# A four-layer graph network on one core: scores, token banks and normalisation in the attention layer

## The chip, the cores and the metric

The kernel runs on one core of one Trainium2 chip. The metric is the device time of one execution in microseconds (us). A core has five engines that run their own instruction streams and meet at semaphores: TensorE (PE in the profile; its weight loads are PEld), VectorE (DVE), ScalarE (ACT), GpSimd (POOL) and SyncE (SP, which issues DMAs here).

## What is computed

64 graphs of 128 nodes with 256 features go through four layers. Each layer normalises its input, applies a relu, and adds its result to the input. The layers are a graph attention, a graph convolution, a gated graph network of three steps, and a masked attention with 8 heads of 32 features. The change touches the last one:

```python
h = jnp.maximum(_layernorm(x, axis=-1), 0.0)
x = x + _L3_gnn_ref(h, adj, ...)

q = (x @ Wq + bq).reshape(b, n, H, HD)
k = (x @ Wk + bk).reshape(b, n, H, HD)
v = (x @ Wv + bv).reshape(b, n, H, HD)
scores = jnp.einsum('bqhd,bkhd->bhqk', q, k) / jnp.sqrt(jnp.float32(HD))
scores = scores + (1.0 - adj)[None, None, :, :] * -1000000000.0
attn = jax.nn.softmax(scores, axis=-1)
out = jnp.einsum('bhqk,bkhd->bqhd', attn, v).reshape(b, n, d)
return out @ Wo + bo
```

## The kernel before

The residual stream `x_stream` (64 graphs x 256 features, nodes on the 128 partitions) stays on the chip through all four layers. The last layer, `layer3` (line 1249), runs over 16 groups `g` of four graphs. A group has two turns, `e` = 0 and 1; a turn `U = 2g + e` handles two graphs, 16 pairs of graph and head, in four row groups `r` of 32 partitions (`HR` = 4, one head of 32 features each). Two turns of group 0 stand ahead of the loop, the loop runs over groups 1 to 13 with two turns each, and the last two groups stand behind it.

Each engine's stream is written out by hand, in the order of its `turn` function; there is no scheduler. An engine works off its instructions in that order, and a `wait_ge` holds up all that stand behind it on the same engine.

TensorE (`turn`, line 1407): transposes the softmax numerators of row groups 0 and 1 (`probabilities`, line 1358), computes the scores of the coming turn (`scores`, line 1336), transposes row groups 2 and 3, projects the outputs of the turn before (`project_outputs`, 1370), multiplies probabilities by values (`attend`, 1382), and transposes the widened reciprocals of the softmax sums (`spread_totals`, 1398). Then turn 0 computes queries and keys of the next group (line 860), and turn 1 its values (line 869) and the transposed tokens of the group after it (`turn_tokens`, line 1306, matmuls at line 1314).

PSUM has eight banks: four score banks `pS[0..3]`, one per row group, which also take queries, keys and values; two transposition banks `pT`; `pO` for the attention's result; and `pW` for the output projection. The transposed tokens go to `pS[2]` and `pS[3]` (`token_banks`, line 1300). The scores of the next turn, which is a turn `e` = 1, overwrite them, and so wait until both halves (`k` = 0 and 1, 128 features each) were read: by ScalarE as `hT_hi` (line 1438) and by VectorE as `hT_lo`, the remainder (line 1553). Projections are computed as three fp32r products of such high and low parts.

VectorE (`turn`, line 1589): adds the mask to the scores (`mask`, 1556), takes row maxima (`maxima`, 1562), adds the projected outputs to `x_stream` (`add_outputs`, 1583), normalises the tokens of the group after next in turn 0 (`norm`, line 1542), scales outputs (`scale_outputs`, 1575), sums the exponentials and inverts the sums (`totals`, 1566), and in turn 1 computes `hT_lo`. GpSimd subtracts the maxima (line 1513), makes the outputs' low part and adds the bias. ScalarE (`turn`, line 1482) copies transposes out of PSUM, widens the inverted sums, takes exponentials (line 1464) and evacuates queries, keys, values, outputs and `hT_hi`. SyncE stores the result.

Of the kernel before, what the change touches and what calls it, by code (L numbers as in the profile page):

```python
# [14 lines left out]
F32 = mybir.dt.float32  # L15
# [6 lines left out]
GB = 4  # L22
# [1226 lines left out]
def layer3(nc, c, att, out):  # L1249
# [8 lines left out]
    with ExitStack() as ctx:  # L1258
# [40 lines left out]

        def token_banks(g):  # L1300

            return pT if isinstance(g, int) and g == 1 else pS[2:]

        @block.tensor
        def _(pe):
            def turn_tokens(g):

                pe.wait_ge(normed, g * GB + GB)
                banks = token_banks(g)
                for k in range(C):  # L1310
                    if banks is not pT:
                        pe.wait_ge(masked, (2 * g - 2) * HR + 3 + k)
                    for b in range(GB):
                        last = pe.transpose(banks[k][:, b * N:b * N + N], xn[:, b, k * 128:k * 128 + 128], c.ident[:])
                    last.then_inc(t_ready, 1)
# [20 lines left out]
            def scores(g, e):  # L1336

                U = 2 * g + e
                pe.wait_ge(qT_ready, g * C + C)
                pe.wait_ge(kT_ready, g * C + C)  # L1340
                if e:
                    pe.wait_ge(v_taken, g * 2 + 2)
                    if exists(g + 1):
                        pe.wait_ge(hT_hi_ready, (g + 1) * C + C)
                        pe.wait_ge(hT_lo_ready, (g + 1) * C + C)
                for first in (0, 2):
                    need(pe, masked, (U - 1) * HR + first + 2)
                    for b in range(UB):
                        for k in range(C):
                            for r in (first, first + 1):  # L1350
                                cols = slice((e * UB + b) * N, (e * UB + b) * N + N)
                                at = (b * C + k) * N
                                last = pe.matmul(pS[r][:, at:at + N], qT[r * HD:r * HD + HD, k, cols],  # L1353
                                                 kT[r * HD:r * HD + HD, k, cols], start=True, stop=True)
                                if b * C + k == M - 1:
                                    last.then_inc(s_ready, 1)

            def probabilities(U, p, heads):

# [47 lines left out]
            def turn(g, e):  # L1407
                U = 2 * g + e
                nxt = coming(g, e)
                probabilities(U, e, (0, 1))  # L1410
                if nxt:
                    scores(*nxt)
                probabilities(U, e, (2, 3))
                if not isinstance(g, int) or U > 0:
                    project_outputs(U - 1)
                attend(g, e)
                spread_totals(U)
                if e == 0 and exists(g + 1):
# [14 lines left out]
        def _(act):  # L1433
            def take_tokens(g):
                banks = token_banks(g)
                for k in range(C):
                    act.wait_ge(t_ready, g * C + k + 1)
                    act.activation(hT[0][:, k, :], banks[k][:], ACT.Relu).then_inc(hT_hi_ready, 1)

            def take_queries(g):  # L1440
                for k in range(C):
# [40 lines left out]
            def turn(g, e):  # L1482
                U = 2 * g + e
                nxt = coming(g, e)
                take_probabilities(U)
                widen_totals(U)
                if nxt:
                    exponentials(U + 1, 1 - e, range(3))
                take_spread(U)
                if nxt:  # L1490
                    exponentials(U + 1, 1 - e, (3,))
                if e == 0 and exists(g + 1):
                    take_queries(g + 1)
                elif exists(g + 1):
                    take_values(g + 1, 0)
                take_outputs(U)
                if e == 0 and exists(g + 1):
                    take_keys(g + 1)
                elif exists(g + 1):
                    take_values(g + 1, 1)  # L1500
                    if exists(g + 2):
                        take_tokens(g + 2)

            take_tokens(1)
            exponentials(0, 0, range(HR))
            over_turns(act, turn)
# [32 lines left out]

        @block.vector  # L1540
        def _(dve):
            def norm(g):
                need(dve, t_ready, g * C)
                for b in range(GB):
                    i = g * GB + b
                    dve.tensor_scalar(xn[:, b, :], flat(c.x[:, bass.ds(i, 1), :]), c.rstd[:, bass.ds(i, 1)],  # L1546
                                      c.nmr[:, bass.ds(i, 1)], ALU.mult, ALU.add).then_inc(normed, 1)

            def take_tokens(g):
                banks = token_banks(g)  # L1550
                for k in range(C):
                    dve.wait_ge(hT_hi_ready, g * C + k + 1)
                    dve.scalar_tensor_tensor(hT[1][:, k, :], banks[k][:], 0.0, hT[0][:, k, :].bitcast(F32),  # L1553
                                             ALU.max, ALU.subtract).then_inc(hT_lo_ready, 1)

            def mask(U, r):
                dve.wait_ge(s_ready, U * HR + r + 1)
# [8 lines left out]
            def totals(U, p):  # L1566

                for r in range(HR):
                    dve.wait_ge(prob_ready, U * HR + r + 1)
                    dve.tensor_reduce(total[:, r], prob[p][:, r], AX.X, ALU.add).then_inc(total_ready, 1)  # L1570
                dve.wait_ge(total_ready, U * HR + HR)
                need(dve, wide_ready, U)
                dve.reciprocal(rtotal[:], total[:]).then_inc(rtotal_ready, 1)
# [38 lines left out]
            norm(1)  # L1612
            mask(0, 0)
            mask(0, 1)
            maxima(0, 0)
            maxima(0, 1)
            mask(0, 2)
            mask(0, 3)
            maxima(0, 2)
            maxima(0, 3)  # L1620
            take_tokens(1)
            totals(0, 0)
            over_turns(dve, turn)
            add_outputs(2 * G - 1, (2 * G - 1) * UB, G - 1)

# [53 lines left out]
```

## Time and profile before

| | |
|---|---|
| median of three runs | 1555.08 us (1551.8 to 1559.36) |
| the profiled execution's own time | 1555.22 us |
| its span, first to last instruction | 1553.1 us |
| granted TensorE clock, mean over the span | 0.970 |
| busy: TensorE, VectorE, ScalarE, GpSimd | 1451.7, 1110.9, 946.5, 467.1 us |
| TensorE's weight loads, busy | 1220.8 us |
| first scores of the last layer | at 1115.78 us |

Busy time is an engine's share of the span with an instruction at work; matmuls are pipelined, so a busy TensorE is not one at its peak. The clock is the share of full speed that the chip grants TensorE. The timeline view merges equal instructions that follow one another: its rows give start, time taken, engine, line, operation, output and inputs, and how many (x8); in brackets stands the idle time before and who ended it. One float32 matmul of the scores or of `attend` is two instructions there (x32 for 16 calls); a transpose is one. The stretches view gives the busy time of each engine between two points.

### The profile page before, as it was taken

How to read it: one execution, taken by the hardware profiler on the slowest of the kernel's cores; microseconds unless marked ns; L12 is line 12 of the kernel's file. 1: busy time of each engine (PE TensorE's matmuls, PEld its weight loads, DVE VectorE, ACT ScalarE, POOL GpSimd, SP SyncE). 2: the span in 40 equal slices, each digit the busy share in tenths (PEclk: the TensorE clock that was granted, in tenths of full speed). 3: DMA queues.
4: the chain of work that ended last, by engine and by line, in shares of the span. 5: the costliest groups of instructions: out<-in, count | busy, mean ns of one | idle time of the engine just before them, and what ended most of it. 6: DMA issues, size and time to landing. Idle time of an engine off the chain costs nothing. (4 is left out here: it accounts for less than half of the span.)

```text
span 1553.1 us, 27770 instructions
## 1 busy us (share of the span) xinstructions
PE 1451.7 (93%) x9561; PEld 1220.8 (79%) x9561; DVE 1110.9 (72%) x2077; ACT 946.5 (61%) x1766; POOL 467.1 (30%) x494
## 2 busy tenths in 40 slices
PE   4999879999999999999999999999899898989886
PEld 3666679888888888888888888888678787878876
DVE  3899989665766667567666675675778787778775
ACT  4888867555656555555665665565456665666655
POOL 2699968300100001001000010000245454544544
PEclk9999979999999999999999999999889999999999
DMA  9000000000000000000000000000000000000000
GB/s 310 17 0 0 0 1 0 1 1 0 1 1 0 0 0 0 0 0 0 0 0 0 0 0 0 0 1 0 1 15 21 14 20 20 20 20 20 20 21 28
DMA packets 23086, 21.63 MB, mean 14 GB/s; under 512 B 3328, under 2 KB 22144, under 8 KB 23040
## 3 DMA queue, kind: packets, MB, share of 16 engines
q1 hardware_dynamic: 23040, 21.05, 4.2%
q8 instruction: 25, 0.41, 0.1%
q14 instruction: 21, 0.17, 0.0%
HBM read 12.66 MB, written 8.39 MB: 14 GB/s over the span
## 5 line engine op out<-in xcount | busy, mean ns | idle before, releaser
L197 POOL TENSOR_TENSOR l_ve<-l_mv,eps 128x4 f32<-128x4 f32 x32 | 6.5, 203 | 787.8 <-DVE l_mv L189 787.8
L1513 POOL TENSOR_TENSOR l_logit<-l_logit,l_top 128x512 f32<-128x512 f32 x128 | 131.3, 1047 | 149.3 <-DVE l_top L1564 149.3
L1177 DVE TENSOR_TENSOR l_aT_lo<-l_pT,l_aT_hi 128x512 fp32r<-128x512 f32 x94 | 63.6, 690 | 130.7 <-ACT l_aT_hi L1092 130.7
L1464 ACT ACTIVATE l_prob<-l_logit 128x512 f32<-128x512 f32 x128 | 79.5, 629 | 74.9 <-POOL l_logit L1513 74.7
L1458 ACT ACTIVATE l_probT<-l_pT 128x512 f32<-128x512 f32 x128 | 71.3, 603 | 82.6 <-PE l_pT L1367 82.5
L1185 DVE TENSOR_TENSOR l_d<-l_hv,l_hT 128x1024 f32<-128x1024 f32 x48 | 59.0, 1228 | 77.2 <-ACT l_hv L1100 76.4
L1559 DVE TENSOR_TENSOR l_logit<-l_pS,mask 128x512 f32<-128x512 f32 x128 | 84.6, 684 | 38.7 <-PE l_pS L1353 38.7
L1100 ACT ACTIVATE l_hv<-l_pH,bh 128x512 f32<-128x512 f32 x96 | 66.2, 689 | 71.1 <-PE l_pH L959 71.1
L1353 PE MATMUL l_pS<-l_kT,l_qT 32*128 32x128 f32 x1024 | 61.1, 301 | 44.5 <-DVE l_hT_lo L1553 40.7
L1106 ACT ACTIVATE l_hT_hi<-l_hT 128x512 fp32r<-128x512 f32 x64 | 39.6, 634 | 103.2 <-DVE l_hT L1193 103.2
L1092 ACT ACTIVATE l_aT_hi<-l_pT 128x512 fp32r<-128x512 f32 x94 | 54.2, 592 | 67.9 <-PE l_pT L999 67.9
L1353 PEld LDWEIGHTS l_pS<-l_kT,l_qT 32*128 32x128 f32 x1024 | 54.7, 201 | 50.6 <-issue 50.6
L999 PEld LDWEIGHTS l_pT<-adjT,l_nat 128*128 128x128 f32 x752 | 90.4, 191 | 5.1
L999 PE MATMUL l_pT<-adjT,l_nat 128*128 128x128 f32 x752 | 91.5, 275 | 0.0
L1367 PE MATMUL l_pT<-ident,l_prob 128*128 128x128 f32 x512 | 79.7, 306 | 7.6 <-DVE l_hT_lo L1553 4.0
L1126 ACT ACTIVATE l_r<-l_pR,br 128x512 f32<-128x512 f32 x96 | 62.0, 679 | 37.3 <-PE l_pR L959 35.2
L1214 DVE TENSOR_TENSOR l_rh<-l_r,l_hT 128x512 f32<-128x512 f32 x96 | 63.2, 686 | 25.4 <-ACT l_r L1126 25.4
L1564 DVE TENSOR_REDUCE l_top<-l_logit 128x4 f32<-128x512 f32 x128 | 81.2, 676 | 0.0
L959 PE MATMUL l_pR<-l_hT_hi,u3T_hi 128*128 128x512 f32 x192 | 76.3, 397 | 3.7 <-PEq L702 3.7
L959 PE MATMUL l_pH<-l_rh_hi,u5T_hi 128*128 128x512 f32 x192 | 79.7, 415 | 0.0
L1220 DVE TENSOR_TENSOR l_rh_lo<-l_rh,l_rh_hi 128x512 fp32r<-128x512 f32 x96 | 61.9, 687 | 24.8 <-ACT l_rh_hi L1132 24.8
L959 PE MATMUL l_pH<-l_aT_hi,w5T_hi 128*128 128x512 f32 x192 | 79.6, 415 | 0.0
(255 smaller groups left out, 4662.8 us busy)
## 6 DMA issues: line engine op xcount, KB each, us to landing
x_stream<-in_x SPq DMA_DIRECT2D x16, 512.0 KB, 8.5
out<-x_stream SPq DMA_DIRECT2D x32, 256.0 KB, 2.1
l_raw_w<-in_L_gnn_w_w SPq DMA_DIRECT2D x3, 512.0 KB, 8.1
l_raw_u<-in_L_gnn_u_w SPq DMA_DIRECT2D x2, 256.0 KB, 8.6
a_bc<-in_L_gnn_a SPq DMA_DIRECT2D x1, 256.0 KB, 3.9
W<-in_L_gnn_W SPq DMA_DIRECT2D x1, 256.0 KB, 4.4
l_L_gnn_Wq<-in_L_gnn_Wq SPq DMA_DIRECT2D x1, 256.0 KB, 8.0
l_L_gnn_Wk<-in_L_gnn_Wk SPq DMA_DIRECT2D x1, 256.0 KB, 7.5
```

What stands on the lines that cost most here:

```text
L959: ins = pe.matmul(out[:], weight[wi][:, k, co * 128:co * 128 + 128], moving[mi][:, k, :], start=first and n == 0, stop=last and n == len(t ...
L999: last = pe.matmul(pT[k][:, b * N:b * N + N], nat[:, b, k * 128:k * 128 + 128], c.adjT[:], start=True, stop=True)
L1100: act.activation(hv[:, co, :], pH[co][:], ACT.Tanh, bias=c.bh[:, co:co + 1]).then_inc(hv_tanh, 1)
L1177: dve.tensor_tensor(aT[1][:, k, :], pT[k][:], aT[0][:, k, :].bitcast(F32), ALU.subtract).then_inc(a_lo_ready, 1)
L1214: dve.tensor_tensor(rh[:, co, :], r[:, co, :], hT[q][:, co, :], ALU.mult).then_inc(rh_ready, 1)
L1353: last = pe.matmul(pS[r][:, at:at + N], qT[r * HD:r * HD + HD, k, cols], kT[r * HD:r * HD + HD, k, cols], start=True, stop=True)
L1367: last = pe.transpose(pT[r % 2][:, m * N:m * N + N], prob[p][:, r, m, :], c.ident[:])
L1458: act.activation(probT[:, r, :], pT[r % 2][:], ACT.Copy).then_inc(probT_ready, 1)
L1464: act.activation(flat(prob[p][:, r]), flat(logit[:, r]), ACT.Exp).then_inc(prob_ready, 1)
L1513: pool.tensor_tensor(logit[:, r], logit[:, r], bcast(top[:, r], N), ALU.subtract).then_inc(shifted, 1)
L1559: dve.tensor_tensor(logit[:, r], pS[r][:].rearrange("p (m n) -> p m n", n=N), bcast_mid(c.mask[:], M), ALU.add).then_inc(masked, 1)
L1564: dve.tensor_reduce(top[:, r], logit[:, r], AX.X, ALU.max).then_inc(top_ready, 1)
```

## The change

All of it is in `layer3`.

- The scores go through the four row groups in turn for each graph and feature half, instead of groups 0 and 1 first and 2 and 3 after them, with one wait for all four masks of the turn before.
- The second half of the transposed tokens goes to `pW` in place of `pS[3]`. The scores of turn 1 wait for the first half alone; the wait for the second stands ahead of the output projection. The transposes into `pW` wait until VectorE has added the outputs that lay there (`x_ready`).
- VectorE takes masks and maxima in another order, all ahead of the addition of outputs; three of the four sums precede `hT_lo`, the fourth sum and the reciprocal follow it.
- The normalisation moves from VectorE (all four graphs in turn 0) to ScalarE (two graphs per turn, with the relu in it, behind the widening). The copies of tokens lose their relu and maximum: `Copy` on ScalarE, a subtraction on VectorE.
- On ScalarE the third exponential stands behind the copy of the spread instead of ahead of it. At the layer's start VectorE takes the tokens of group 1 ahead of the first masks.

```diff
         def token_banks(g):
-            return pT if isinstance(g, int) and g == 1 else pS[2:]
+            return pT if isinstance(g, int) and g == 1 else [pS[2], pW]
...
             def turn_tokens(g):
                 pe.wait_ge(normed, g * GB + GB)
                 banks = token_banks(g)
+                if banks is not pT:
+                    pe.wait_ge(masked, (2 * g - 2) * HR + 3)
+                    pe.wait_ge(x_ready, 2 * g - 3)
                 for k in range(C):
-                    if banks is not pT:
-                        pe.wait_ge(masked, (2 * g - 2) * HR + 3 + k)
...
             def scores(g, e):
...
                     if exists(g + 1):
-                        pe.wait_ge(hT_hi_ready, (g + 1) * C + C)
-                        pe.wait_ge(hT_lo_ready, (g + 1) * C + C)
-                for first in (0, 2):
-                    need(pe, masked, (U - 1) * HR + first + 2)
-                    for b in range(UB):
-                        for k in range(C):
-                            for r in (first, first + 1):
+                        pe.wait_ge(hT_hi_ready, (g + 1) * C + 1)
+                        pe.wait_ge(hT_lo_ready, (g + 1) * C + 1)
+                need(pe, masked, (U - 1) * HR + HR)
+                for b in range(UB):
+                    for k in range(C):
+                        for r in range(HR):
...
                 probabilities(U, e, (2, 3))
+                if e == 0 and exists(g + 1):
+                    pe.wait_ge(hT_hi_ready, (g + 1) * C + C)
+                    pe.wait_ge(hT_lo_ready, (g + 1) * C + C)
                 if not isinstance(g, int) or U > 0:
                     project_outputs(U - 1)
...
-                    act.activation(hT[0][:, k, :], banks[k][:], ACT.Relu).then_inc(hT_hi_ready, 1)
+                    act.activation(hT[0][:, k, :], banks[k][:], ACT.Copy).then_inc(hT_hi_ready, 1)
+
+            def norm(g, graphs):
+                need(act, t_ready, g * C)
+                for b in graphs:
+                    i = g * GB + b
+                    act.activation(xn[:, b, :], flat(c.x[:, bass.ds(i, 1), :]), ACT.Relu, bias=c.nmr[:, bass.ds(i, 1)],
+                                   scale=c.rstd[:, bass.ds(i, 1)]).then_inc(normed, 1)
...
                 widen_totals(U)
+                if exists(g + 2):
+                    norm(g + 2, (2 * e, 2 * e + 1))
                 if nxt:
-                    exponentials(U + 1, 1 - e, range(3))
+                    exponentials(U + 1, 1 - e, (0, 1))
                 take_spread(U)
                 if nxt:
-                    exponentials(U + 1, 1 - e, (3,))
+                    exponentials(U + 1, 1 - e, (2, 3))
...
+            norm(1, range(GB))
             take_tokens(1)
...
-            def norm(g):
-                need(dve, t_ready, g * C)
-                for b in range(GB):
-                    i = g * GB + b
-                    dve.tensor_scalar(xn[:, b, :], flat(c.x[:, bass.ds(i, 1), :]), c.rstd[:, bass.ds(i, 1)],
-                                      c.nmr[:, bass.ds(i, 1)], ALU.mult, ALU.add).then_inc(normed, 1)
...
-                    dve.scalar_tensor_tensor(hT[1][:, k, :], banks[k][:], 0.0, hT[0][:, k, :].bitcast(F32),
-                                             ALU.max, ALU.subtract).then_inc(hT_lo_ready, 1)
+                    dve.tensor_tensor(hT[1][:, k, :], banks[k][:], hT[0][:, k, :].bitcast(F32), ALU.subtract
+                                      ).then_inc(hT_lo_ready, 1)
...
                 if nxt:
-                    mask(U + 1, 0)
-                    mask(U + 1, 1)
-                    maxima(U + 1, 0)
-                    maxima(U + 1, 1)
-                    mask(U + 1, 2)
+                    masks_and_maxima(U + 1)
                 if not isinstance(g, int) or U > 0:
                     add_outputs(U - 1, (U - 1) * UB, g if e else g - 1)
-                if nxt:
-                    mask(U + 1, 3)
-                    maxima(U + 1, 2)
-                    maxima(U + 1, 3)
-                if e == 0 and exists(g + 2):
-                    norm(g + 2)
                 scale_outputs(U)
                 if nxt:
-                    totals(U + 1, 1 - e)
+                    totals(U + 1, 1 - e, range(3))
                 if e and exists(g + 2):
                     take_tokens(g + 2)
+                if nxt:
+                    totals(U + 1, 1 - e, (3,))
+                    invert_totals(U + 1)
```

On TensorE, at the scores of turn 0 inside the loop, stood before:

```order
L1344 ISA [waits l3_v_taken,l3_kT_ready,l3_qT_ready]
L1353 MATMUL l_pS<-l_kT,l_qT 128x128 [waits l3_masked,l3_hT_lo_ready,l3_hT_hi_ready]
L1353 MATMUL l_pS<-l_kT,l_qT 128x128 x7
L41 REGISTER_ALU
L1353 MATMUL l_pS<-l_kT,l_qT 128x128 [waits l3_masked]
L1353 MATMUL l_pS<-l_kT,l_qT 128x128 x7
```

and with the change stands (`REGISTER_ALU` and `ISA` rows carry waits and addresses):

```order
L1345 ISA [waits l3_v_taken,l3_kT_ready,l3_qT_ready]
L41 REGISTER_ALU [waits l3_hT_lo_ready,l3_hT_hi_ready]
L1353 MATMUL l_pS<-l_kT,l_qT 128x128 [waits l3_masked]
L1353 MATMUL l_pS<-l_kT,l_qT 128x128 x15
L1361 REGISTER_ALU
```

The scores are one block behind one wait. The tokens' wait stands ahead of them in either, for half of the count now; for the whole count it comes a second time with the first matmul of the output projection.

On VectorE, in turn 1 of group 0, where `l_hT_lo` is the tokens' remainder, `l_o` the scaled output and `x_stream` the addition of outputs, stood before:

```order
L1559 TENSOR_TENSOR l_logit<-l_pS,mask 128x512 x2
L1564 TENSOR_REDUCE l_top<-l_logit 128x4 x2
L1559 TENSOR_TENSOR l_logit<-l_pS,mask 128x512
L1587 TENSOR_TENSOR x_stream<-l_pW,x_stream 128x512
L1559 TENSOR_TENSOR l_logit<-l_pS,mask 128x512
L1564 TENSOR_REDUCE l_top<-l_logit 128x4 x2
L1581 TENSOR_TENSOR l_o<-l_pO,l_spread 128x512
L1570 TENSOR_REDUCE l_total<-l_prob 128x4 x4
L1573 RECIPROCAL l_rtotal<-l_total 128x16
L1553 SCALAR_TENSOR_TENSOR l_hT_lo<-l_pS,l_hT_hi 128x512 x2
```

and now, from the second maximum on:

```order
L1570 TENSOR_REDUCE l_top<-l_logit 128x4
L1565 TENSOR_TENSOR l_logit<-l_pS,mask 128x512
L1570 TENSOR_REDUCE l_top<-l_logit 128x4
L1565 TENSOR_TENSOR l_logit<-l_pS,mask 128x512
L1570 TENSOR_REDUCE l_top<-l_logit 128x4 x2
L1605 TENSOR_TENSOR x_stream<-l_pW,x_stream 128x512
L1599 TENSOR_TENSOR l_o<-l_pO,l_spread 128x512
L1586 TENSOR_REDUCE l_total<-l_prob 128x4 x3
L1559 TENSOR_TENSOR l_hT_lo<-l_pS,l_hT_hi 128x512
L1559 TENSOR_TENSOR l_hT_lo<-l_pW,l_hT_hi 128x512
L1586 TENSOR_REDUCE l_total<-l_prob 128x4
L1591 RECIPROCAL l_rtotal<-l_total 128x16
```

The remainder moved ahead of the last sum and the reciprocal, its second half reads `l_pW`, and the addition moved behind all masks and maxima.

## Rows read from the trace of the kernel before

**Rows 1.** The waits by engine, 1150 to 1510 us: us in total, times, longest.

```profile
PE l_pS L1353 <- DVE l_hT_lo L1553: 40.7, 14, 3.1
```

**Rows 2.** The timeline of TensorE, one group of the loop (start, us taken).

```profile
1262.31 2.44 PE L1353 MATMUL l_pS<-l_kT,l_qT 32*128 32x128 f32 x32 [2.91 <-DVE l_hT_lo L1553]
...
1276.09 1.72 PE L1353 MATMUL l_pS<-l_kT,l_qT 32*128 32x128 f32 x32
...
1280.20 1.08 PE L1393 MATMUL l_pO<-l_probT,v 128*32 128x128 f32 x32
1281.21 0.66 PE L1404 MATMUL l_pT<-ident,l_wide 128*128 128x128 f32 x4
...
1284.54 1.04 PE L1314 MATMUL l_pS<-ident,l_xn 128*128 128x128 f32 x8
1285.41 1.04 PE L1367 MATMUL l_pT<-ident,l_prob 128*128 128x128 f32 x8
1289.36 2.20 PE L1353 MATMUL l_pS<-l_kT,l_qT 32*128 32x128 f32 x32 [2.90 <-DVE l_hT_lo L1553]
```

**Rows 3.** Stretches: length, busy PE, PEld, DVE, ACT, POOL, then clock, DMA share, GB/s.

```profile
1155.80:1504.18 348.38, 310.40 (x3225) 278.05 (x3225) 274.88 (x468) 212.56 (x390) 170.13 (x143) 0.95 0.06 20
1236.86:1262.31 25.45, 22.54 (x248) 20.10 (x249) 21.14 (x36) 16.41 (x30) 13.08 (x11) 1.00 0.06 21
1262.31:1289.36 27.05, 24.14 (x249) 21.61 (x249) 21.14 (x36) 16.29 (x30) 13.09 (x11) 0.94 0.06 19
1528.62:1546.40 17.78, 10.98 (x152) 9.47 (x152) 11.31 (x20) 9.73 (x18) 7.02 (x7) 1.00 0.09 31
68.46:71.87 3.41, 3.41 (x10) 2.69 (x8) 3.28 (x8) 3.30 (x7) 3.25 (x5) 0.50 0.00 0
```

**Rows 4.** The timeline of VectorE, the same group.

```profile
1277.26 1.29 DVE L1559 TENSOR_TENSOR l_logit<-l_pS,mask 128x512 f32<-128x512 f32 x2 [0.91 <-PE l_pS L1353]
...
1280.52 0.69 DVE L1587 TENSOR_TENSOR x_stream<-l_pW,x_stream 128x512 f32 x1 [0.19 <-PE l_pW L1378]
...
1285.37 2.45 DVE L1570 TENSOR_REDUCE l_total<-l_prob 128x4 f32<-128x512 f32 x4
...
1288.03 1.22 DVE L1553 SCALAR_TENSOR_TENSOR l_hT_lo<-l_pS,l_hT_hi 128x512 fp32r<-128x512 f32 x2
```

**Rows 5.** The timeline of GpSimd, the same group.

```profile
1279.22 2.04 POOL L1513 TENSOR_TENSOR l_logit<-l_logit,l_top 128x512 f32<-128x512 f32 x2 [0.90 <-DVE l_top L1564]
1282.48 2.04 POOL L1513 TENSOR_TENSOR l_logit<-l_logit,l_top 128x512 f32<-128x512 f32 x2 [1.22 <-DVE l_top L1564]
```

**Rows 6.** The timeline of ScalarE, the same group.

```profile
1279.41 0.63 ACT L1469 ACTIVATE l_wide<-l_rtotal 128x512 f32<-128x512 f32 x1
...
1283.56 0.63 ACT L1464 ACTIVATE l_prob<-l_logit 128x512 f32<-128x512 f32 x1 [1.63 <-POOL l_logit L1513]
...
1284.58 0.62 ACT L1464 ACTIVATE l_prob<-l_logit 128x512 f32<-128x512 f32 x1
...
1286.57 1.09 ACT L1438 ACTIVATE l_hT_hi<-l_pS 128x512 fp32r<-128x512 f32 x2
```

**Rows 7.** Stretches of line 1353 alone: length, busy PE, PEld (instructions begun), clock.

```profile
1276.07:1276.75 0.68, 0.66 (x13) 0.68 (x15) 1.00 0.00 0
1276.07:1277.00 0.93, 0.91 (x22) 0.93 (x24) 1.00 0.00 0
```

**Rows 8.** Groups of instructions by form: busy us, mean ns, idle before (ScalarE; VectorE).

```profile
L728 ACT ACTIVATE h<-x_stream,nmr,rstd 128x256 f32 x32 | 16.6, 591 | 0.0
...
L1546 DVE TENSOR_SCALAR l_xn<-x_stream,rstd,nmr 128x256 f32 x48 | 29.4, 673 | 0.0
```

**Rows 9.** The timeline of VectorE where the last layer begins.

```profile
1115.63 3.45 DVE L1546 TENSOR_SCALAR l_xn<-x_stream,rstd,nmr 128x256 f32<-128x256 f32 x4 [2.33 <-PEq L900]
```

**Rows 10.** The timeline of TensorE at two shorter stalls (in brackets).

```profile
66.85 1.15 PE L308 MATMUL y<-l_rows_b,l_rows_a 2*128 2x128 f32 x8 [0.66 <-ACT l_rows_b L413]
...
1528.62 1.72 PE L1353 MATMUL l_pS<-l_kT,l_qT 32*128 32x128 f32 x32 [1.10 <-ACT v L884]
```

More of the change, by code:

```diff
@@ L1343, in scores @@
                     if exists(g + 1):
-                        pe.wait_ge(hT_hi_ready, (g + 1) * C + C)
-                        pe.wait_ge(hT_lo_ready, (g + 1) * C + C)
-                for first in (0, 2):
-                    need(pe, masked, (U - 1) * HR + first + 2)
-                    for b in range(UB):
-                        for k in range(C):
-                            for r in (first, first + 1):
[L1351 to L1356, printed above, removed]
+                        pe.wait_ge(hT_hi_ready, (g + 1) * C + 1)
[4 more added lines that the diff above has]
+                        for r in range(HR):
+                            cols = slice((e * UB + b) * N, (e * UB + b) * N + N)
+                            at = (b * C + k) * N
+                            last = pe.matmul(pS[r][:, at:at + N], qT[r * HD:r * HD + HD, k, cols],
+                                             kT[r * HD:r * HD + HD, k, cols], start=True, stop=True)
+                            if b * C + k == M - 1:
+                                last.then_inc(s_ready, 1)
             def probabilities(U, p, heads):
@@ L1564, in maxima, with masks_and_maxima, totals, invert_totals @@
                 dve.tensor_reduce(top[:, r], logit[:, r], AX.X, ALU.max).then_inc(top_ready, 1)
-            def totals(U, p):
-                for r in range(HR):
+            def masks_and_maxima(U):
+                mask(U, 0)
+                mask(U, 1)
+                maxima(U, 0)
+                mask(U, 2)
+                maxima(U, 1)
+                mask(U, 3)
+                maxima(U, 2)
+                maxima(U, 3)
+            def totals(U, p, heads):
+                for r in heads:
                     dve.wait_ge(prob_ready, U * HR + r + 1)
                     dve.tensor_reduce(total[:, r], prob[p][:, r], AX.X, ALU.add).then_inc(total_ready, 1)
+            def invert_totals(U):
                 dve.wait_ge(total_ready, U * HR + HR)
@@ L1592, in turn @@
                 if nxt:
-                    mask(U + 1, 0)
-                    mask(U + 1, 1)
-                    maxima(U + 1, 0)
-                    maxima(U + 1, 1)
-                    mask(U + 1, 2)
+                    masks_and_maxima(U + 1)
                 if not isinstance(g, int) or U > 0:
                     add_outputs(U - 1, (U - 1) * UB, g if e else g - 1)
-                if nxt:
-                    mask(U + 1, 3)
-                    maxima(U + 1, 2)
-                    maxima(U + 1, 3)
-                if e == 0 and exists(g + 2):
-                    norm(g + 2)
                 scale_outputs(U)
                 if nxt:
-                    totals(U + 1, 1 - e)
+                    totals(U + 1, 1 - e, range(3))
                 if e and exists(g + 2):
                     take_tokens(g + 2)
[L1612 to L1620, printed above, removed]
+                if nxt:
+                    totals(U + 1, 1 - e, (3,))
+                    invert_totals(U + 1)
             take_tokens(1)
-            totals(0, 0)
+            masks_and_maxima(0)
+            totals(0, 0, range(HR))
+            invert_totals(0)
             over_turns(dve, turn)
```

## The prediction

> **What bounds the kernel now.** First the granted clock and the busy shares by stretch, then the waits, then one group of the loop on each engine. In the 13 periods from 1155.80 to 1504.18 us TensorE is busy for 310.4 of 348.4 us, more than any other engine (VectorE 274.9, ScalarE 212.6) [rows 3]. The waits show that TensorE stands still for one thing there: the scores of line 1353 wait for the low half of the tokens, 14 times, 40.7 us, 2.91 us each [rows 1]. So a period (two turns, one group of four graphs) is TensorE's own work, one stall of 2.91 us, and what the clock adds: a period at clock 1.00 takes 25.45 us, one whose mean is 0.94 takes 27.05 us [rows 3]. In the latter the scores right behind the stall take 2.44 us, where the other turn's take 1.72 us [rows 2]. The two levels are 2.4 and 1.2 GHz; a low stretch costs 1.60 us. With n of them in 13 periods, 13 x 25.45 + 1.60 n = 348.4, so n = 11 of 13; I take 12 of the 14 stalls.
>
> The reader is to see in the chain of one group why the stall is there. The tokens of the next group are turned at 1284.54 [rows 2], copied by ScalarE at 1286.57, after an exponential, a value copy, the output copy and a second value copy, which ran back to back from 1284.58 [rows 6]; VectorE takes the residuals only at 1288.03, behind four sums and the reciprocal [rows 4]; TensorE, idle since 1286.46, goes on at 1289.36 [rows 2].
>
> **The change, part by part.**
>
> *Scores.* 32 matmuls, 1.72 us, in two halves of two row groups each. How two and four row groups compare is seen where the halves overlap: 13 have run by 0.68 us, and 9 more start in the next 0.25 us [rows 7], 28 ns each, against 52 ns before. The nearest row for a whole block is the 32 matmuls of line 1393, which go to four column groups in turn: 1.08 us [rows 2]. Bounds: 1.72 (no gain) and 32 x 28 ns = 0.90 us. I take 1.08: 0.64 us per turn. The first mask starts no earlier (1277.26, where it would now wait for 1276.09 + 1.08 = 1277.17), so in turns whose end is set by VectorE nothing is gained; I count 30 of 32 turns: **19.2 us**.
>
> *The stall.* I walk the second turn again, on the clock of the rows, from scores at 1276.09.
> VectorE, from 1277.26: eight mask and maximum instructions of 0.6 us (two take 1.29 with the last one's latency [rows 4]), done at 1282.1. The third and fourth mask are no longer behind the addition at 1280.52, so the maxima come at 1279.1, 1280.3, 1281.5 and 1282.1. GpSimd's subtractions take 1.0 us each [rows 5]: the last ends at 1283.6, where the rows have 1284.5. VectorE then adds outputs (1282.1 to 1282.7), scales (its spread is copied by ScalarE at about 1282.0; TensorE's transposes for it start 0.64 earlier than 1281.21) to 1283.3, and does three sums to 1285.1.
> ScalarE: widening ends near 1279.4; two normalisations at 0.52 us (16.6 us for 32 of this form [rows 8]) run to 1280.4, just past the first subtraction at 1280.2, and an exponential of 0.52 catches that up under subtractions of 1.0. The last exponential starts at 1283.7, so the chain of four instructions in front of the tokens' copy starts 0.9 us earlier: the copy of half one starts at 1285.7 and lands at 1286.3. TensorE has turned the tokens by then (from 1283.9).
> VectorE, idle since 1285.1, subtracts half one by 1287.0; the sum and reciprocal that stood ahead of it (0.6 and 0.25 us) come behind. Scores start at 1287.1. TensorE was done at 1286.46 - 0.64 = 1285.82, so 1.28 us of stall are left, 1.63 less, 14 times: **22.8 us**. Half two lands 0.6 us later, under the scores and the eight transposes behind them; the output projection, which now waits for it, comes 2 us after the scores' start, so this new wait costs nothing. Without that cover it would cost the 0.6. The reciprocal, later by one residual against the scores, lands near 1288.3; ScalarE's widening needs it only behind the copies of the last two heads, a microsecond later. The scores' one wait for all four masks of the turn before is for instructions a turn old, and costs nothing. Bounds: 0 stall left (a gain of 40.7) and 2.91 (none).
>
> *The clock.* Of shorter stalls the trace has few: 1.10 us at 1528.62 with the clock at 1.00 behind it, but also 0.66 us at 66.85 with 0.50 behind it [rows 3, 10]. Most are followed by nothing. I take it that 1.28 us leaves the clock up: 12 x 1.60 = **19.2 us**. Bounds: 0 and 19.2.
>
> *Normalisation on ScalarE.* It leaves VectorE 2.45 us per group (29.4 us for 12 groups [rows 8]) and costs ScalarE 4 x 0.52 = 2.08. ScalarE is then busy 212.6/13 + 2.1 = 18.4 us per group, under the 22.5 us that a period comes to. In the other turn the scaling of outputs no longer stands behind it. Costed at nothing beyond the walk; the idle time before the exponentials hides it (1.63 us before one [rows 6]).
> The rows say that this form is cheaper on ScalarE (0.52 us against 0.61). The Trainium skill, "ScalarE: Activation LUTs", section "Rules for kernel authors", says the opposite: elementwise multiply, add and relu belong on VectorE, up to about three times faster per element (in bf16). Read so, the four would cost ScalarE an estimated 3 x 2.45 = 7.4 us per group, the stall would come back whole, and the scores alone would be gained: 1536 us. The trace's number disagrees here, and I go by it.
>
> *The rest.* Tokens by `Copy` and a subtraction instead of a maximum: same shapes, nothing. At the layer's start the first masks now wait behind the tokens' residuals (after TensorE and ScalarE), in exchange for 3.45 us of normalisation ahead of them [rows 9]: I take 1 us lost, and 1 us won in the last group, where the masks move forward. DMAs: none added, none moved.
>
> **The sum.** 19.2 + 22.8 + 19.2 = 61.2 us, against the profiled execution's 1555.2 us: **1494 us**. The median of the runs, 1555.08, is the same to 0.1 us. What a measurement can tell from no change is about 0.5%, 7.8 us.
>
> **The rivals.**
> - *Clock stays.* A stall of 1.28 us is enough for the low clock: 19.2 us less, **1513 us**. For it: the 0.66 us stall; against it: the 1.10 us one. Partly so lies between.
> - *Four row groups run no faster than two*: the change doesn't do what it says for the scores. The stall falls, as TensorE comes 0.64 later, further to 0.64: the tokens come by the chain over VectorE, GpSimd and ScalarE, of which the scores' first half was the start. Then 19.2 us are lost and 14 x 0.64 = 9 of it come back: **1504 us**; with a clock that stays as well, about 1520. Against: 28 ns each in the overlap.
> - *ScalarE late.* Its queue, not the subtractions, sets the tokens, and the 1.04 us per turn lie wholly on the path: 14 x 1.04 = 14.6, and the stall of 2.3 us keeps the clock low (19.2): **1528 us**. (The skill's rule named above is the strong form of this.) For it: four instructions back to back in front of the tokens; against: idle time in front of the exponentials.
> - *Slower.* The tokens' second half sits in the projection's bank, so turning waits for VectorE's addition of the same turn, which now stands behind eight instructions. By the walk it lands at 1282.8, and TensorE arrives at 1283.9: 1.1 us to spare. Each microsecond beyond that stalls TensorE and delays the tokens equally. With the clock low as before, 42 us of gain are left, 3.0 per group; the addition would have to land 4.1 us late to turn the sign, and 4.7 late gives **1564 us**. Nothing in the rows is that late.
> - *More than forecast.* The stall goes whole: 18 us more, **1476 us**.
>
> **How the numbers follow.** Forecast 0.50; clock stays 0.20; row groups no faster 0.10; ScalarE late 0.09; stall gone 0.06; slower 0.03; all of it hidden, within 0.5%, 0.02. The range takes in the forecast, the clock's case, the row groups' case and the better half of the stall gone: 1480 to 1518; left out are ScalarE late, half of the sixth, slower and nothing, 0.17. Faster by over 0.5%: 0.95; within: 0.02; slower: 0.03.
>
> **What would show it.** Right: line 1353 in the second turn at about 1.1 us for 32; one stall per period of near 1.3 us, still on the tokens' residual; clock 1.00 through the loop; a period of about 22.6 us. Wrong in one step: line 1353 still at 1.7; low clock behind the stalls; ScalarE without idle time before its exponentials; TensorE waiting at the turning of tokens (line 1315) or at the output projection. A period over 27 us, or a stall at line 1315 of more than 4 us, would make the whole forecast wrong.

## The result, and the profile after

The changed kernel takes 1496.70 us (median of 4 runs, 1495.36 to 1498.63) against 1556.51 (4 runs): a ratio of 0.9613, 95% interval 0.9595 to 0.9631. Its profiled execution took 1498.63 us, span 1496.9, mean granted clock 0.986, where the one of before had 0.970.

The last layer runs from its first scores to the end: 1115.78 to 1553.09 before, 1119.84 to 1496.85 after, 437.3 and 377.0 us, 60.3 less. In the profiled executions of this document that layer begins anywhere between 1111.6 and 1119.8 us, so the layers ahead scatter by several us that no edit here touches; what follows compares the last layer alone.

The stretches of the changed kernel, cut like those of [rows 3] (first scores to the fourth block, 13 periods, the rest; columns as there):

```profile
1119.84:1154.63 34.79, 27.18 (x285) 23.16 (x285) 25.97 (x44) 25.70 (x47) 19.40 (x16) 0.85 0.03 9
1154.63:1451.23 296.60, 278.69 (x3224) 246.72 (x3225) 244.26 (x417) 238.92 (x444) 170.47 (x143) 1.00 0.07 23
1451.23:1496.85 45.62, 34.53 (x404) 30.38 (x404) 29.50 (x51) 25.12 (x45) 19.76 (x17) 0.91 0.09 30
```

The 13 periods fell from 348.38 to 296.60 us, 26.80 to 22.82 each, and the clock in them is 1.00 where it was 0.95 [rows 3]. The first stretch was 40.02 us and the last 48.91 before.

The waits of the changed kernel, 1130 to 1470 us (us in total, times, longest):

```profile
ACT l_prob L1474 <- POOL l_logit L1526: 31.6, 74, 0.9
...
PE l_pS L1353 <- DVE l_hT_lo L1559: 19.3, 14, 1.5
DVE l_hT_lo L1559 <- ACT l_hT_hi L1441: 16.2, 14, 1.2
```

TensorE still stands still for one thing, and for the same one as in [rows 1], 14 times, 1.38 us instead of 2.91. The last line is new: VectorE, which takes the remainder, now waits for ScalarE's copy of the tokens. ScalarE itself still waits for GpSimd's subtractions ahead of its exponentials.

One group, first TensorE (start, us taken; in brackets the idle time ahead):

```profile
1257.56 1.17 PE L1353 MATMUL l_pS<-l_kT,l_qT 32*128 32x128 f32 x32
...
1265.44 0.60 PE L1315 MATMUL l_pS<-ident,l_xn 128*128 128x128 f32 x4
1265.88 0.60 PE L1315 MATMUL l_pW<-ident,l_xn 128*128 128x128 f32 x4
1266.32 1.04 PE L1367 MATMUL l_pT<-ident,l_prob 128*128 128x128 f32 x8
1268.76 1.17 PE L1353 MATMUL l_pS<-l_kT,l_qT 32*128 32x128 f32 x32 [1.41 <-DVE l_hT_lo L1559]
```

then VectorE, whose first row here is the addition of outputs:

```profile
1263.50 0.68 DVE L1605 TENSOR_TENSOR x_stream<-l_pW,x_stream 128x512 f32 x1
1264.15 0.69 DVE L1599 TENSOR_TENSOR l_o<-l_pO,l_spread 128x512 f32<-128x512 f32 x1
1264.76 1.86 DVE L1586 TENSOR_REDUCE l_total<-l_prob 128x4 f32<-128x512 f32 x3
1267.79 0.69 DVE L1559 TENSOR_TENSOR l_hT_lo<-l_pS,l_hT_hi 128x512 fp32r<-128x512 f32 x1 [1.16 <-ACT l_hT_hi L1441]
```

and ScalarE, from the last exponential:

```profile
1265.14 0.63 ACT L1474 ACTIVATE l_prob<-l_logit 128x512 f32<-128x512 f32 x1 [0.37 <-POOL l_logit L1526]
1265.68 0.58 ACT L884 ACTIVATE v<-l_pS 128x512 f32<-128x512 f32 x1
1266.16 0.62 ACT L1490 ACTIVATE l_oT_hi<-l_o 128x512 fp32r<-128x512 f32 x1
1266.68 0.59 ACT L884 ACTIVATE v<-l_pS 128x512 f32<-128x512 f32 x1
1267.16 0.59 ACT L1441 ACTIVATE l_hT_hi<-l_pS 128x512 fp32r<-128x512 f32 x1
```

The prediction's walk had its scores at 1276.09; here they start at 1257.56, so its times stand 18.53 us later than these. It put the last exponential at 1283.7 (here 1265.14, that is 1283.67), the copy at 1285.7 (1285.69), TensorE's arrival at 1285.82 (1267.35, 1285.88) and the scores at 1287.1 (1268.76, 1287.29). Four instructions still stand between the last subtraction and the tokens' copy, back to back, and VectorE idles for 1.16 us in front of the remainder: the stall that is left lies in ScalarE's queue, which tokens_before_outputs tests below.

### The profile page after: what moved, and what is told of

It is laid out like the page before. It is cut to its first block and busy times, and to the rows that moved or that the text cites. A ratio compares the mean times of both kernels' runs of the same rounds, so it can differ in the third digit from the quotient of the medians.

```text
span 1496.9 us, 27798 instructions
## 1 busy us (share of the span) xinstructions
PE 1414.8 (95%) x9561; PEld 1184.6 (79%) x9561; DVE 1073.8 (72%) x2017; ACT 976.4 (65%) x1826; POOL 467.0 (31%) x494
## 5 line engine op out<-in xcount | busy, mean ns | idle before, releaser
L1586 DVE TENSOR_REDUCE l_total<-l_prob 128x4 f32<-128x512 f32 x128 | 79.9, 677 | 0.3 <-ACT l_prob L1474 0.3
L1137 ACT ACTIVATE l_z<-l_z,bz 128x512 f32<-128x512 f32 x96 | 64.0, 719 | 22.1 <-DVE l_z L1227 22.1
L1367 PE MATMUL l_pT<-ident,l_prob 128*128 128x128 f32 x512 | 70.6, 282 | 8.1 <-ACT l_prob L1474 5.1
```

The costliest lines, as they stand in the source:

```text
L1137: act.activation(z[:, co, :], z[:, co, :], ACT.Sigmoid, bias=c.bz[:, co:co + 1]).then_inc(z_sig, 1)
L1367: last = pe.transpose(pT[r % 2][:, m * N:m * N + N], prob[p][:, r, m, :], c.ident[:])
```

## The experiments

Three kernels make one part of the change alone on the kernel before; seven undo one part, or two, of the change; two change the stall itself. The table has for each the ratio to the kernel before on the same chip, and from its profile the last layer, the stall in the second turn, a period whose clock is 1.00 throughout, and how many of the 13 periods of the loop have a mean below that (0.94 or less in each one counted).

| Kernel | Ratio [95%] | Layer, us | Stall | Period | Low, of 13 |
|---|---|---|---|---|---|
| before | 1 | 437.3 | 2.91 | 25.45 | 11 |
| the change | 0.9613 [0.9595, 0.9631] | 377.0 | 1.37 | 22.80 | 0 |
| only_four_row_groups | 1.0011 [0.999, 1.0032] | 441.9 | 3.33 | none | 13 |
| only_mask_order | 0.9827 [0.9803, 0.9851] | 410.5 | 2.04 | 24.57 | 5 |
| only_first_half | 0.9885 [0.986, 0.991] | 419.5 | 2.31 | 24.85 | 7 |
| two_row_groups | 0.9659 [0.9639, 0.9678] | 384.9 | 0.67 | 23.21 | 0 |
| old_mask_order | 0.9721 [0.9698, 0.9744] | 394.1 | 1.95 | 23.92 | 0 |
| both_halves | 0.9707 [0.9686, 0.9729] | 392.4 | 1.97 | 23.40 | 4 |
| tokens_last | 0.9614 [0.9591, 0.9636] | 377.0 | 1.37 | 22.80 | 0 |
| spread_third | 0.962 [0.9596, 0.9644] | 377.2 | 1.37 | 22.80 | 0 |
| spread_third_tokens_last | 0.9721 [0.9686, 0.9755] | 393.4 | 2.15 | 23.58 | 3 |
| norm_on_vector | 0.9623 [0.9583, 0.9663] | 378.5 | 1.37 | 22.80 | 0 |
| late_tokens | 0.9894 [0.9865, 0.9923] | 423.1 | 2.72 | none | 13 |
| tokens_before_outputs | 0.9541 [0.952, 0.9562] | 365.6 | 0.35 | 22.10 | 0 |

### One part alone

**only_four_row_groups**: the kernel before with the changed kernel's scores.

```diff
-                for first in (0, 2):
-                    need(pe, masked, (U - 1) * HR + first + 2)
...
-                            for r in (first, first + 1):
+                need(pe, masked, (U - 1) * HR + HR)
...
+                        for r in range(HR):
```

> The kernel before with nothing changed but the order of the scores. Terms that add up: 19 us less, about 1537 us. The chain that sets the stall: TensorE arrives 0.6 us earlier at a stall that ends when it did, so the stall grows to about 3.5 us and one turn of two gains, 9 us less, about 1547 us; the clock stays low behind the stalls.

1559.65 us against 1558.8: nothing, and both expectations missed. Its waits (1140 to 1480 us), and its 13 periods (columns as above), say where the gain went:

```profile
PE l_pS L1352 <- DVE l_hT_lo L1552: 43.2, 13, 3.3
```

```profile
1149.04:1504.07 355.03, 311.77 (x3224) 278.42 (x3225) 273.68 (x468) 214.77 (x390) 170.28 (x143) 0.87 0.06 19
```

The block is faster (1.17 us for 32 at full clock, as in the changed kernel), but TensorE then waits 3.33 us instead of 2.91, and the clock behind that is low for longer: a mean of 0.87 or 0.88 in each period where it was 0.94. TensorE's own work and the stall are 21.43 + 3.33 = 24.76 us, and the period is 27.31: low clock costs 2.55 us here, where it was 1.60. Nine of the ten executions had a mean clock of 0.954 to 0.957; the one with 0.969 took 1547.70 us, the second expectation's number. Speeding the engine that bounds the loop, while its one stall is fed by another chain, gave back all of it.

**only_mask_order**: the kernel before with masks and maxima ahead of the addition of outputs.

```diff
                     maxima(U + 1, 0)
+                    mask(U + 1, 2)
                     maxima(U + 1, 1)
-                    mask(U + 1, 2)
-                if not isinstance(g, int) or U > 0:
-                    add_outputs(U - 1, (U - 1) * UB, g if e else g - 1)
-                if nxt:
                     mask(U + 1, 3)
...
+                if not isinstance(g, int) or U > 0:
+                    add_outputs(U - 1, (U - 1) * UB, g if e else g - 1)
```

> The kernel before with masks and maxima alone in the changed order (all eight ahead of the addition). If the order of VectorE is what makes the tokens late, GpSimd's last subtraction ends 0.9 us earlier, the stall falls from 2.91 to about 2.0 us (14 x 0.9 = 13 us less), and with stalls of that length the clock falls as often as in the run with both halves, 5 times of 14 and not 12: 11 us less. About 1532 us. If the clock stays low behind each: 1543 us. If the gain needs the other parts too: 1556 us.

1529.12 us against 1557.48, the largest gain of a part alone: the stall is 0.87 us shorter, and five periods instead of eleven have a low clock. No engine does less work. The subtractions start sooner, and the exponentials and the tokens' copy with them. What ends the stall is still VectorE, which scales the outputs late, behind the spread that ScalarE copies after its third exponential, and then works off four sums and the reciprocal:

```profile
1249.07 2.46 DVE L1570 TENSOR_REDUCE l_total<-l_prob 128x4 f32<-128x512 f32 x4
1251.56 0.25 DVE L1573 RECIPROCAL l_rtotal<-l_total 128x16 f32<-128x16 f32 x1
1251.73 1.22 DVE L1553 SCALAR_TENSOR_TENSOR l_hT_lo<-l_pS,l_hT_hi 128x512 fp32r<-128x512 f32 x2
```

The remainders start right behind the reciprocal, with no idle time, and end at 1252.95; the scores start at 1253.05. ScalarE had copied both halves by 1251.35, so its copy did not hold them up.

**only_first_half**: the kernel before with half two of the tokens in the projection's bank, and scores that wait for half one.

```diff
-            return pT if isinstance(g, int) and g == 1 else pS[2:]
+            return pT if isinstance(g, int) and g == 1 else [pS[2], pW]
...
-                        pe.wait_ge(hT_lo_ready, (g + 1) * C + C)
+                        pe.wait_ge(hT_lo_ready, (g + 1) * C + 1)
```

> The kernel before with the second half of the tokens in the projection's bank and the scores waiting for the first half alone, nothing else changed. The first residual ends 0.55 us ahead of the second: stall 2.35 us, 8 us less, and the clock low behind some 9 of 14 instead of 12, 5 us less: about 1544 us. If all 14 remain followed by the low clock: 1550 us. If the new wait of the transposes for the addition costs something: more than 1550, with a wait at the transposes of the tokens.

1540.62 us: the stall is 0.60 us shorter, one remainder, and seven periods have a low clock. TensorE does not wait at the transposes into the projection's bank.

### One part undone

**two_row_groups**: the change with the old scores (the first diff, read backwards).

> The changed kernel with the scores in two halves of two row groups again. If the three terms simply add up, 0.64 us comes back in each of 30 turns: 1497 + 19 = 1516 us. If the tokens' chain over VectorE, GpSimd and ScalarE, which starts with the first mask and not with the last score, sets the stall, only the turn that TensorE bounds pays: the stall shrinks from 1.37 to about 0.75 us, 14 x 0.64 = 9 us come back, about 1506 us. If four row groups run no faster: 1497 us and 1.17 us for 32 in both.

1504.33 us against 1558.8. Its waits name the copy of the tokens:

```profile
PE l_pS L1354 <- ACT l_hT_hi L1442: 8.7, 13, 0.7
```

A block takes 1.72 us again, in both turns, but in the second turn TensorE merely arrives later at the same wait: 0.67 us of stall where the change has 1.37. So the period grows by 0.41, not by 1.10. The prediction's second rival had named both for this case, a stall of 0.64 and 1504 us; how far that was luck stands below.

**old_mask_order**: the change with the masks' old order (the second diff, read backwards).

> The changed kernel with masks and maxima in the old order (the fourth mask and the last two maxima behind the addition of outputs). The walk of the prediction: the last subtraction, and with it the tokens' copies, 0.9 us later; the stall is 2.2 us, 14 x 0.9 = 13 us more, about 1510 us, and more if the clock falls behind a stall of that length (up to 22 us on top). If ScalarE's own queue sets the tokens: 1497 us.

1513.35 us. The stall is 1.95, and a second wait comes up ahead of the scores of the first turn:

```profile
PE l_pS L1353 <- DVE l_hT_lo L1559: 27.5, 14, 2.1
PE l_pS L1353 <- issue: 6.0, 13, 0.5
```

In the first turn it is the keys: later subtractions make later exponentials, and ScalarE copies the keys behind them:

```profile
1259.07 1.26 ACT L879 ACTIVATE l_kT<-l_pS,bk 128x512 f32<-128x512 f32 x2
1260.43 1.17 PE L1353 MATMUL l_pS<-l_kT,l_qT 32*128 32x128 f32 x32 [0.49 <-issue]
```

The keys end at 1260.33, 0.1 us ahead of these scores. The stall's growth of 0.58 and this wait of 0.49 make nearly all of the 1.12 us by which the period grew. The clock stayed at 1.00.

**both_halves**: the change with scores that wait for both halves.

```diff
-                        pe.wait_ge(hT_hi_ready, (g + 1) * C + 1)
-                        pe.wait_ge(hT_lo_ready, (g + 1) * C + 1)
+                        pe.wait_ge(hT_hi_ready, (g + 1) * C + C)
+                        pe.wait_ge(hT_lo_ready, (g + 1) * C + C)
```

> The changed kernel, its scores waiting for both halves of the tokens (the banks as changed). The second residual ends 0.6 us behind the first: the stall is 1.95 us instead of 1.37, 14 x 0.57 = 8 us more, about 1505 us, if the clock stays at 1.00 behind a stall of that length. If a stall of 2 us is enough for the low clock, up to 14 x 1.6 = 22 us on top, up to 1527 us. If the bank alone mattered: 1497 us.

1511.07 us: 0.60 us more of stall, and four periods of 25.0 to 25.1 with a low clock beside nine of 23.40.

**tokens_last**: the change with the remainders behind all four sums and the reciprocal.

```diff
-                    totals(U + 1, 1 - e, range(3))
+                    totals(U + 1, 1 - e, range(HR))
+                    invert_totals(U + 1)
                 if e and exists(g + 2):
                     take_tokens(g + 2)
-                if nxt:
-                    totals(U + 1, 1 - e, (3,))
-                    invert_totals(U + 1)
```

> The changed kernel with the tokens' residuals behind all four sums and the reciprocal again. The prediction named the 0.85 us of the last sum and the reciprocal as what the residual no longer waits for; by that, 14 x 0.85 = 12 us more, about 1509 us. The trace of the changed kernel shows VectorE idle for 1.16 us ahead of the residual, waiting for ScalarE; by that the sum and the reciprocal fit into the idle time and nothing changes: 1497 us.

**spread_third**: the change with the third exponential back ahead of the spread's copy.

```diff
-                    exponentials(U + 1, 1 - e, (0, 1))
+                    exponentials(U + 1, 1 - e, range(3))
                 take_spread(U)
                 if nxt:
-                    exponentials(U + 1, 1 - e, (2, 3))
+                    exponentials(U + 1, 1 - e, (3,))
```

> The changed kernel with ScalarE's third exponential ahead of the spread's copy again. The scaling on VectorE and with it the sums come up to 0.7 us later, but the residual waits 1.16 us for ScalarE anyway: nothing, within 2 us of 1497. If the place of the spread alone explains the 0.6 us per period that no single part has claimed so far: 8 us more, 1505 us.

1497.34 and 1497.57 us: nothing, for either. In tokens_last VectorE is through with the reciprocal and still waits 0.27 us for ScalarE's copy. In spread_third its sums come later, and the remainder, which stands ahead of the last one, is in time. So they were undone together.

**spread_third_tokens_last**:

> Both at once: the third exponential ahead of the spread's copy, and the residuals behind all four sums and the reciprocal. Each alone fits into VectorE's 1.16 us of idle time ahead of the residual; together they take 0.7 + 0.85 us, and the stall grows by 0.4 to 0.8 us: 6 to 11 us more, 1503 to 1508 us, plus some microseconds where the clock falls behind stalls near 2 us. If they stay free together: 1497 us.

1512.76 us against 1557.96, with a stall of 2.15. VectorE, second turn:

```profile
1266.53 0.69 DVE L1599 TENSOR_TENSOR l_o<-l_pO,l_spread 128x512 f32<-128x512 f32 x1 [1.17 <-issue]
1267.14 2.46 DVE L1586 TENSOR_REDUCE l_total<-l_prob 128x4 f32<-128x512 f32 x4
1269.63 0.25 DVE L1591 RECIPROCAL l_rtotal<-l_total 128x16 f32<-128x16 f32 x1
1269.80 0.65 DVE L1559 TENSOR_TENSOR l_hT_lo<-l_pS,l_hT_hi 128x512 fp32r<-128x512 f32 x1
```

Scaling waits 1.17 us for the late spread, all four sums and the reciprocal follow, and the remainder starts 1.47 us after ScalarE's copy began (1268.33). Each of the two parts covers for the other: worth nothing apart, some 15 us together.

**norm_on_vector**: the change with the normalisation back on VectorE, and with it the relu and the maximum in the tokens' copies (the excerpt leaves this out).

```diff
-                if exists(g + 2):
-                    norm(g + 2, (2 * e, 2 * e + 1))
...
+                if e == 0 and exists(g + 2):
+                    norm(g + 2)
                 scale_outputs(U)
```

> The changed kernel with the normalisation back on VectorE (all four graphs in turn 0, ahead of the scaling of outputs, with the relu and the maximum in the tokens' copies again). If the 1.04 us per turn on ScalarE cost nothing on the path: within 3 us of 1497. If ScalarE was made late by them: the stall is up to 1 us shorter, up to 14 us less, 1483 us. If VectorE's 2.45 us in turn 0 now matter: up to 14 x 2.4 = 34 us more, 1531 us.

1499.56 us, and the same period. Its 13 periods:

```profile
1152.86:1449.52 296.66, 278.62 (x3224) 246.58 (x3225) 269.98 (x469) 215.47 (x392) 170.70 (x143) 1.00 0.07 23
```

ScalarE is busy 23.45 us less than in the changed kernel, VectorE 25.72 more: four normalisations cost ScalarE 1.80 us per period and VectorE 1.98 (the tokens' copies take the same time with and without the maximum), and both have that time idle. ScalarE's idle time ahead of its exponentials in the 13 periods is 51.9 us here and 28.3 in the changed kernel: the normalisation went into it.

### The stall itself

**late_tokens**: both_halves and tokens_last at once, and two further sums into a spare buffer ahead of the remainders (the excerpt shows these sums alone).

```diff
                 if e and exists(g + 2):
+                    for r in range(2):
+                        dve.tensor_reduce(spare[:, r], prob[1 - e][:, r], AX.X, ALU.add).then_inc(spared, 1)
                     take_tokens(g + 2)
```

> The changed kernel with both halves awaited at the scores, the residuals behind all sums, and two more sums of 0.6 us into a spare tile ahead of them: a stall of about 2.9 us as before the change, with all else as changed. Waiting alone: 14 x 1.5 = 21 us more, about 1518 us with the clock at 1.00. If the clock falls behind stalls of this length as it did before, 1.6 us each on top, 12 to 14 times, 19 to 22 us: about 1538 us.

1540.08 us against 1556.26. Its waits and its 13 periods:

```profile
PE l_pS L1355 <- DVE l_hT_lo L1561: 35.4, 13, 2.8
```

```profile
1151.71:1491.02 339.31, 303.94 (x3225) 270.89 (x3225) 257.86 (x442) 239.94 (x442) 170.49 (x143) 0.92 0.06 20
```

TensorE's instructions are those of the change, but it is busy 303.94 us for them instead of 278.69. The stall is 1.35 us longer and the period 3.29 (339.31 - 296.60 = 42.71 over 13): 17.6 us are waiting, and 25 are the clock, low in each of the 13 periods. Making TensorE wait longer for the same instructions was enough to bring the low clock back.

**tokens_before_outputs**: the change with ScalarE's queue in another order: values, tokens' half one, values, half two, then the outputs' copy.

```diff
                     take_values(g + 1, 0)
+                    if exists(g + 2):
+                        take_tokens(g + 2, (0,))
+                    take_values(g + 1, 1)
+                    if exists(g + 2):
+                        take_tokens(g + 2, (1,))
                 take_outputs(U)
...
-                    take_values(g + 1, 1)
-                    if exists(g + 2):
-                        take_tokens(g + 2)
```

> The changed kernel with ScalarE's order in turn 1 as values, tokens, values, tokens, outputs, instead of values, outputs, values, tokens, tokens. If ScalarE's queue is what the tokens wait for now, the first copy starts 1.0 us earlier and the stall falls from 1.37 to about 0.3 us: 14 to 15 us less, about 1483 us. If the outputs' copy, 1.4 us later, holds up the output projection or GpSimd, the gain is smaller or gone: 1490 to 1500 us, with a wait at the output projection.

1485.17 us against 1558.8, 0.9541: below both kernels. Its waits and its 13 periods:

```profile
PE l_pS L1353 <- DVE l_hT_lo L1560: 3.1, 9, 0.4
PE l_pS L1353 <- ACT l_hT_hi L1441: 1.9, 5, 0.5
```

```profile
1151.17:1438.36 287.19, 281.41 (x3224) 247.12 (x3225) 245.46 (x416) 238.22 (x444) 170.42 (x143) 1.00 0.07 24
```

ScalarE, second turn, from the last exponential:

```profile
1258.99 0.63 ACT L1474 ACTIVATE l_prob<-l_logit 128x512 f32<-128x512 f32 x1 [0.36 <-POOL l_logit L1527]
1259.52 0.58 ACT L884 ACTIVATE v<-l_pS 128x512 f32<-128x512 f32 x1
1260.00 0.59 ACT L1441 ACTIVATE l_hT_hi<-l_pS 128x512 fp32r<-128x512 f32 x1
```

The copy of half one begins 1.01 us behind the last exponential's start, where it was 2.02, and the stall goes from 1.37 to 0.35. The period falls by 0.70 only, as TensorE is busy 0.21 us more in each (281.41 against 278.69 us over 13) and has some short gaps besides; why is not shown. TensorE is busy 281.4 of 287.2 us: what is left in this loop is nearly all its own work.

## Why the prediction came out as it did

**The chain was the right one.** The walk's times hold to within 0.2 us at each step, and undoing a part that lay on the chain moved the stall. The terms, for the 13 periods:

| Term | Forecast, us | Measured, us |
|---|---|---|
| scores, 26 turns | 26 x 0.64 = 16.6 | 26 x 0.55 = 14.3 |
| stall | 13 x 1.63 = 21.2 | 13 x 1.54 = 20.0 |
| clock, 11 periods | 11 x 1.60 = 17.6 | 348.4 - 13 x 25.45 = 17.5 |
| sum | 55.4 | 51.8 |

The sum measured is the difference of the two stretches. *Scores* were mis-sized: a block takes 1.17 us, not 1.08; four row groups run a little behind four column groups. *The stall* is 1.37 instead of 1.28, since the scores started 0.19 us later than walked, and TensorE arrived 0.06 later. The remainder itself was on time: it ends at 1268.48, that is 1287.01 on the walk's clock. What came late is the step from its end to the first score, 0.28 us in this group and 0.24 in most, where the kernel before takes 0.1 (1289.25 to 1289.36). All ten kernels with the scores in one block have the 0.24, all four with the old scores the 0.1. The one wait for all masks puts a register instruction between the tokens' wait and the first score; that this makes the 0.14 us is likely, but no run separates it. *The clock* came back whole: 1.00 in all 13 periods.

**The layer's start was missed.** It was to lose 1 us beyond the sum's terms, and the last group to win one. The stretch ahead of the loop became 5.2 us shorter instead and the last one 3.3; 8.5 us against the 5.8 that the four turns, one stall and one low clock in them came to. The stretch ahead of the loop was, before (columns as above):

```profile
1115.78:1155.80 40.02, 31.78 (x284) 27.67 (x285) 32.41 (x54) 22.83 (x39) 19.35 (x16) 0.74 0.03 8
```

TensorE's idle time in it is nearly the same in both kernels, 8.24 and 7.61 us. It is busy 4.60 us less; three blocks of scores at 0.55 give 1.65 of that, and the rest goes with the clock, 0.85 instead of 0.74. This does not follow the parts: spread_third, with the loop of the change, has 0.81 and 35.21 us there, two_row_groups 0.73 and 38.53. What sets it is not shown. So it is luck that these ends and the two smaller terms nearly cancel: 60.3 us in the layer, against 61.2.

**A term of the sum is not the worth of a part.** The sum gave the scores 19.2 us. Alone they are worth nothing (only_four_row_groups), undone in the changed kernel some 7 us (ratios of 0.9659 and 0.9613), of which 5.3 lie in the 13 periods (301.85 against 296.60 us). In the second turn what TensorE saves is waited for, and the first score follows the tokens 0.14 us later; the first turn keeps its 0.55. That makes the 0.41 us a period, of 1.10 saved, and it is kept only when the longer stall leaves the clock up. The prediction's own rival on row groups had this mechanism. Its 1504 us was met in part by luck: it put the loss at 10 us, on a forecast that was 2.7 us low. What made the tokens early is the masks' order (0.88 us of a clean period alone), the first half (0.60) and the pair of spread and remainder (0.78, undone).

**Normalisation on ScalarE** cost nothing, as costed, and brought nothing to the loop; the order of the other queues carries the change. 1.80 us for four on ScalarE stand against 1.98 on VectorE. The Trainium skill, "ScalarE: Activation LUTs", section "Rules for kernel authors", puts relu, add and multiply on VectorE and calls it up to about 3 times faster per element in bf16. These tiles are f32, and this case's trace shows no such gain for them.

**The rivals.** The clock did not stay low. The transposes at line 1315 never waited: the addition lands at 1264.18, TensorE arrives at 1265.44, 1.3 us to spare where 1.1 were walked. ScalarE has idle time ahead of its exponentials, 0.37 us at the last; but the rival that had ScalarE late had the right engine for what is left, as tokens_before_outputs shows. That order is also the way by which the stall went nearly whole, at 1485 us where the last rival had said 1476.

## What to carry to other kernels

Before speeding the engine that bounds a loop, look for the stall that it will run into, and walk back through each queue that feeds it; a reorder on an engine that is not the bound gave more here than taking a third off the bound's scores. Test parts alone and undone: one that does nothing alone can be worth something later, and two that each do nothing when undone can cover for one another. When a stall has been cut, walk its chain again, since the next thing in the queue is often only in the wrong order.

## What was not expected of the hardware

In this loop a stall of TensorE can cost more than its length, by steps; late_tokens shows it with the stall alone made longer. Over these kernels the stall in the second turn and the number of the 13 periods with a low clock were: 0.35, 0.67 and 1.37 us: none; 1.95: none; 1.97: four; 2.04: five; 2.15: three; 2.31: seven; 2.72: all, four of them for longer; 2.91: eleven; 3.33: all, and longer. A low stretch behind the stall costs some 1.6 us (25.04 against 23.40, 26.14 against 24.57, 27.05 against 25.45), and 2.55 behind the stalls of 3.33; in the two levels, part of the period at 1.2 GHz instead of 2.4. The length of the stall alone does not settle it near 2 us: old_mask_order, with 1.95, has none, and both_halves, with 1.97, has four; the mean clock was 0.985 in each of the four executions of old_mask_order, 0.978 to 0.983 in those of both_halves. The low periods come at nearly even distances (both_halves: periods 1, 4, 8 and 11; only_mask_order: 2, 4, 7, 10 and 12), which does not look like chance. What sets the distance, and what tells these two kernels apart, stays open.
